# Four graph layers on one core: edge slots per destination node, a gradient computed beside its product, and collecting stages joined with the layers after them

### Which function is being tuned?

```python
h = jnp.maximum(_layernorm(x, axis=-1), 0.0)
x = x + _L0_gnn_ref(h, ..., src, dst)       # gradient of a two-layer graph network, times J.T
h = jnp.maximum(_layernorm(x, axis=-1), 0.0)
x = x + _L1_gnn_ref(h, edge_index, edge_attr_4, edge_attr_32, ...)   # per-edge product, then self interaction
h = jnp.maximum(_layernorm(x, axis=-1), 0.0)
x = x + _L2_gnn_ref(h, L2_gnn_W, L2_gnn_b, src, dst)                 # mean of neighbours
h = jnp.maximum(_layernorm(x, axis=-1), 0.0)
x = x + _L3_gnn_ref(h, edge_index, Wq, Wk, Wv, Wo)                   # attention over edges
```

```python
deg_out = jax.ops.segment_sum(ones, src, num_segments=N)
deg_inv = 1.0 / jnp.clip(deg_out, 1.0)
def H_total(y):
    h = jnp.tanh(_gcn_left(y, W1, b1, src, dst, deg_inv, N))
    out = _gcn_left(h, W2, b2, src, dst, deg_inv, N)
    return jnp.sum(deg_out[:, None] * out)
dH = jax.grad(H_total)(x)
return dH @ J.T
```

### Which lines change?

Five things change. (1) The windows are fetched as destinations only; for each node the place of its first edge is counted from them, and 64 sources are fetched for each node. Slots beyond the node's degree get the number 1,000,000 added. A node with over 64 edges sends the whole kernel to its general path. (2) The keys need no destinations, so `edge_keys` is shorter. (3) In the build the one-hot rows for a window are 128 + 100 columns instead of 128 + 200, each window takes two products over 64 partitions and 100 columns instead of one over 128 partitions and 200 columns, the banks are read in another order, and VectorE evicts units 4 and 10 of 16 instead of unit 6. (4) `hamilton_rows` is gone; `gradient_stream` does its work for each block of 256 nodes beside the next block's products. The coefficient that it multiplied in is applied in the split behind it. (5) `product_collect` and `attention_finish` work on groups of 4 gathered columns while later ones are gathered, and carry the self interaction, the norm and the split, or the output layer and the store.

```diff
+SLOTS = WCAP // WD
+OUTSIDE = 1e6
...
             pool.wait_ge(started, 1)
             for k in range(WG):
-                for e, ids in enumerate(("srcq", "dstq")):
-                    pool.indirect_dma_start(out=got[:, k, e, :], out_offset=None, in_=a[ids],
-                                            in_offset=bass.IndirectOffsetOnAxis(ap=winix[:, k:k + 1], axis=0)
+                pool.indirect_dma_start(out=got[:, 0, k, :], out_offset=None, in_=a["dstq"],
+                                        in_offset=bass.IndirectOffsetOnAxis(ap=winix[:, k:k + 1], axis=0)).then_inc(ranged, 16)
+            pool.wait_ge(found, 1)
+            for k in range(WG):
+                for e in range(WD):
+                    pool.indirect_dma_start(out=slots[:, k, e, :], out_offset=None, in_=a["srcq"],
+                                            in_offset=bass.IndirectOffsetOnAxis(ap=nodeix[:, k, e:e + 1], axis=0)
                                             ).then_inc(fetched[k // K], 16)
...
-            v.tensor_scalar(winix[:, :], cnt[:, :], float(HEAD), None, ALU.mult).then_inc(started, 1)
-            with dve.Fori(FIRST, ROUND) as i:
+            link(v.tensor_scalar(base[:, :], cnt[:, :], float(HEAD), None, ALU.mult))
+            v.tensor_copy(winix[:, :], base[:, :]).then_inc(started, 1)
+            with dve.Fori(FIRST, SECOND) as i:
+                round_of_two(i)
+            dve.wait_ge(ranged, 16 * WG)
+            for e in range(WD + 1):
+                link(v.tensor_scalar(lims[:, :], lim[:, :], float(e), None, ALU.add))
+                count_lower(lambda at: got[:, 0, at, 0:WCAP if e else HEAD], WCAP if e else HEAD, lims, below[:, e, :])
+            for e in range(WD):
+                link(v.tensor_tensor(deg[:, :, e], below[:, e + 1, :], below[:, e, :], ALU.subtract))
+                link(v.tensor_tensor(begin[:, :, e], base[:, :], below[:, e, :], ALU.add))
+            v.tensor_copy(nodeix[:, :, :], begin[:, :, :]).then_inc(found, 1)
+            link(v.tensor_reduce(most[:, :], deg[:, :, :].rearrange("p k e -> p (k e)"), AX, ALU.max))
+            link(v.tensor_scalar(m["bad"][:, 3:4], most[:, :], SLOTS + 0.5, None, ALU.is_gt))
+            with dve.Fori(SECOND, PLAIN) as i:
+                round_of_two(i)
+            for g in range(WG // K):
+                at = slice(g * K, g * K + K)
+                dve.wait_ge(fetched[g], 32 * K)
+                if g >= 2:
+                    dve.wait_ge(turned, K * (g - 1))
+                link(v.tensor_tensor(over[:, :, :], m["iota"][:, None, 0:SLOTS].to_broadcast([P, K * WD, SLOTS]),
+                                     deg[:, at, :].rearrange("p k e -> p (k e)")[:, :, None].to_broadcast([P, K * WD, SLOTS]), ALU.is_ge))
+                v.scalar_tensor_tensor(flt[:, g % 2, :, :].rearrange("p k (e c) -> p (k e) c", e=WD), over[:, :, :], OUTSIDE,
+                                       slots[:, at, :, :].rearrange("p k e c -> p (k e) c"), ALU.mult, ALU.add).then_inc(floated, 1)
+                with dve.Fori(PLAIN + g * SPAN, PLAIN + (g + 1) * SPAN) as i:
+                    round_of_two(i)
+            with dve.Fori(PLAIN + WG // K * SPAN, ROUND) as i:
...
+def product_collect(nc, m, a, parts):
...
+            for g in range(NG):
+                at = slice(g * GC, g * GC + GC)
+                x, h, to = m["X"][:, at, :], m["H"][:, at, :], parts[:, at, :]
+                dve.wait_ge(got[g], 16 * GC)
+                dve.wait_ge(mixed, g + 1)
+                link(v.scalar_tensor_tensor(new[:, :, :], psO[g % 2][:, 0:GC * D].rearrange("p (c f) -> p c f", c=GC), SI_SCALE,
+                                            m["agg"][:, at, :], ALU.mult, ALU.add))
+                link(v.tensor_tensor(x, x, new[:, :, :], ALU.add))
+                link(v.tensor_reduce(mu[:, :], x, AX, ALU.add))
+                link(v.tensor_scalar(mu[:, :], mu[:, :], 1.0 / D, None, ALU.mult))
+                link(v.tensor_tensor(new[:, :, :], x, mu[:, :, None].to_broadcast(wide), ALU.subtract))
+                link(v.tensor_tensor(sq[:, :, :], new[:, :, :], new[:, :, :], ALU.mult))
+                link(v.tensor_reduce(var[:, :], sq[:, :, :], AX, ALU.add))
+                v.tensor_scalar(var[:, :], var[:, :], 1.0 / D, EPS, ALU.mult, ALU.add).then_inc(spread, 1)
+                dve.wait_ge(rooted, g + 1)
+                link(v.reciprocal(dev[:, :], dev[:, :]))
+                link(v.tensor_tensor(new[:, :, :], new[:, :, :], dev[:, :, None].to_broadcast(wide), ALU.mult))
+                link(v.tensor_scalar(h, new[:, :, :], 0.0, None, ALU.max))
+                link(v.tensor_copy(sq[:, :, :], h))
+                for k in range(3):
+                    piece = to[:, :, D * k:D * (k + 1)]
+                    if k < 2:
+                        link(v.tensor_copy(piece, sq[:, :, :]))
+                        link(v.tensor_tensor(sq[:, :, :], sq[:, :, :], piece, ALU.subtract))
+                    else:
+                        v.tensor_copy(piece, sq[:, :, :]).then_inc(split, 1)
+            dve.wait_ge(split, NG)
...
+            for j in range(NB):
+                pool.indirect_dma_start(out=m["agg"][:, j, :], out_offset=None, in_=m["SC"],
+                                        in_offset=bass.IndirectOffsetOnAxis(ap=m["ixEnd"][:, j:j + 1], axis=0)).then_inc(got[j // GC], 16)
+            for g in range(NG):
+                pool.wait_ge(got[g], 16 * GC)
...
+def attention_finish(nc, m, a, out, name):
...
+            for k in range(5):
+                sp.wait_ge(added, (k + 1) * (NG // 5))
+                at = slice(k * (NB // 5), (k + 1) * (NB // 5))
+                sp.dma_start(to[:, at, :], m["X"][:, at, :]).then_inc(stored, 16)
+            sp.wait_ge(stored, 80)
...
+            def scale(g):
+                at = slice(g * GC, g * GC + GC)
+                dve.wait_ge(got[g], 16 * GC)
+                link(v.tensor_scalar(den[:, :], rows[:, at, D], 1e-6, None, ALU.add))
+                link(v.reciprocal(den[:, :], den[:, :]))
+                v.tensor_tensor(m["agg"][:, at, :], rows[:, at, 0:D], den[:, :, None].to_broadcast([P, GC, D]), ALU.mult).then_inc(scaled, 1)
+
+            def add(g):
+                at = slice(g * GC, g * GC + GC)
+                dve.wait_ge(mixed, g + 1)
+                link(v.tensor_tensor(m["H"][:, at, :], m["H"][:, at, :], psO[g % 2][:, 0:GC * D].rearrange("p (c f) -> p c f", c=GC), ALU.add))
+                v.tensor_tensor(m["X"][:, at, :], m["X"][:, at, :], m["H"][:, at, :], ALU.add).then_inc(added, 1)
+            for g in range(NG):
+                scale(g)
+                dve.wait_ge(scaled, g + 1)
+                if g >= 1:
+                    add(g - 1)
+            add(NG - 1)
...
-            link(v.scalar_tensor_tensor(m["key1"][:, :], lo, -float(P), src, ALU.mult, ALU.add))
-            link(v.tensor_copy(src, lo))
-            link(v.tensor_scalar(lo, dst, -(WD - 1) / 2.0, None, ALU.add))
-            link(v.tensor_tensor(lo, lo, lo, ALU.mult))
-            link(v.tensor_scalar(lo, lo, (WD / 2.0) ** 2, None, ALU.is_lt))
-            link(v.tensor_tensor(dst, dst, lo, ALU.mult))
-            link(v.tensor_scalar(lo, lo, -1000.0, 1000.0, ALU.mult, ALU.add))
-            link(v.tensor_tensor(dst, dst, lo, ALU.add))
-            link(v.scalar_tensor_tensor(m["key2"][:, :], src, float(WD), dst, ALU.mult, ALU.add))
+            link(v.scalar_tensor_tensor(m["key1"][:, :], lo, -float(P), src[:, :], ALU.mult, ALU.add))
+            link(v.tensor_copy(m["key2"][:, :], lo))
...
-    G, UNIT, LEN = BW // WB, WB // 2, NB * WD
+    G, UNIT = BW // WB, WB // 2
     UNITS = 2 * G
-    MINE = (6,)
+    MINE = (4, 10)
...
-        line = ph.sb("line", [P, LEN], BF16)
         pairs = ph.sb("pairs", [P, 2, 2, BW, 2], BF16)
         hp = ph.sb("hp", [P, 2, WB, P], BF16)
-        hm = ph.sb("hm", [P, 2, WB, LEN], BF16)
+        hm = ph.sb("hm", [P, 2, WB, NB], BF16)
         blk = ph.sb("blk", [P, 2, NB, DB], BF16)
-        ps = [ph.ps(f"ps{u}", [P, UNIT, 256]) for u in range(2)]
-        names = ("lines", "dv", "hot", "made", "put")
-        lines, dv, hot, made, put = (ph.sem(k) for k in names)
+        ps = [ph.ps(f"ps{u}", [P, WD, UNIT, P]) for u in range(2)]
...
-                        ps[j % 2][:, :, 0:LEN].rearrange("p w (s d) -> p w s d", s=NB)).then_inc(kept[j % 2], 1)
+                        ps[j % 2][:, :, :, 0:NB].rearrange("p d w s -> p w s d")).then_inc(kept[j % 2], 1)
...
-                        one_hots(v, line, hp[:, r, :, :], pairs[:, b, 0, steps, :], P)
-                        one_hots(v, line, hm[:, r, :, :], pairs[:, b, 1, steps, :], LEN).then_inc(hot, 1)
+                        one_hots(v, m["iotab"], hp[:, r, :, :], pairs[:, b, 0, steps, :], P)
+                        one_hots(v, m["iotab"], hm[:, r, :, :], pairs[:, b, 1, steps, :], NB).then_inc(hot, 1)
...
-                                last = nc.tensor.matmul(ps[u][:, w, 0:LEN], hp[:, g % 2, s, :], hm[:, g % 2, s, :], start=True, stop=True)
```

(159 more changed lines are left out.)

338 lines of the change are left out of this document (225 added, 113 removed).

### What did one profiled run look like?

How to read it: one execution, slowest core, us unless ns; L and a number is a source line. 1 busy time by engine, 2 the same in 40 slices (tenths; PEclk the granted TensorE clock), 3 DMA queues, 4 the chain that set the end, 5 groups by cost and what they waited for, 6 DMA issues and landing times. The chain is left out here.

```text
span 13727.2 us, 163422 instructions
## 1 busy us (share of the span) xinstructions
PE 5893.7 (43%) x57044; PEld 4287.3 (31%) x57044; DVE 8510.5 (62%) x11740; ACT 3038.4 (22%) x3370; POOL 6915.7 (50%) x7014
## 2 busy tenths in 40 slices
PE   4365649989974555555555552573000000000000
PEld 3344438879972222222222221553000000000000
DVE  8899988854457999999999994322222222222221
ACT  0188860025541111111111110000111111111111
POOL 4131000000007777777777774013777777777775
PEclk9889979989987888888888886897555555555555
DMA  5156559968861111111111110896222222222221
GB/s 231 45 239 258 251 228 413 414 250 303 312 238 35 44 40 39 39 39 39 39 39 39 39 39 18 339 415 241 56 53 52 52 57 52 52 57 53 52 53 29
DMA packets 511329, 1814.99 MB, mean 132 GB/s; under 512 B 163060, under 2 KB 246930, under 8 KB 470418
## 3 DMA queue, kind: packets, MB, share of 16 engines
q1 hardware_dynamic: 261122, 1525.85, 28.6%
q0 software_dynamic: 224928, 175.95, 7.7%
q10 hardware_dynamic: 25200, 112.25, 2.0%
HBM read 1300.81 MB, written 512.67 MB: 132 GB/s over the span
## 5 line engine op out<-in xcount | busy, mean ns | idle before, releaser
L868 POOL DMA_INDIRECT fp_g<-HT,fp_ix x3224 | 3198.4, 992 | 3119.2 <-DMA fp_ix<-src 2122.9
L868 POOL DMA_INDIRECT atf_g<-KV,atf_ix x3224 | 3042.1, 944 | 983.2 <-issue 983.2
L1495 PE MATMUL fp_psW<-fp_v,fp_hid 128*128 128x512 f32 x3224 | 1811.6, 645 | 1842.7 <-DVE fp_p L1565 1837.5
L1908 PE MATMUL acf_psT<-ident,acf_pad 128*128 128x128 f32 x3 | 0.9, 438 | 4071.8 <-DVE acf_pad L1869 4071.8
L1814 DVE TENSOR_TENSOR atf_prod<-atf_qo,atf_g 128x1664 f32<-128x1664 f32 x62 | 117.3, 1891 | 2109.8 <-DMA atf_g<-KV,atf_ix 2109.8
L1495 PEld LDWEIGHTS fp_psW<-fp_v,fp_hid 128*128 128x128 f32 x3224 | 583.5, 202 | 2299.7 <-issue 1696.1
L1908 PEld LDWEIGHTS acf_psT<-ident,acf_pad 128*128 128x128 f32 x3 | 0.5, 211 | 4072.3 <-DVE acf_pad L1869 4072.3
L2132 ACT CAST ba_blk<-ba_ps 128x1600 bf16<-128x1600 f32 x750 | 1098.8, 1561 | 319.0 <-PE ba_ps L2182 316.1
L1565 DVE TENSOR_TENSOR fp_p<-fp_psW,fp_vp 128x256 f32<-128x256 f32 x2418 | 1040.4, 485 | 0.0
L2182 PE MATMUL ba_ps<-ba_hm,ba_hp 128*128 128x200 bf16 x6400 | 770.4, 273 | 518.1 <-DVE ba_hm L2013 212.8
L1548 DVE TENSOR_REDUCE fp_pq<-fp_p 128x128 f32<-128x1024 f32 x806 | 973.7, 1208 | 0.0
(11 more groups left out here) (371 smaller groups left out, 11680.6 us busy)
## 6 DMA issues: line engine op xcount, KB each, us to landing
F<-ba_blk SPq DMA_DIRECT2D x50, 6400.0 KB, 16.7
d_tiles<-F SPq DMA_DIRECT2D x500, 640.0 KB, 6.4
tp_tiles<-F SPq DMA_DIRECT2D x250, 1280.0 KB, 6.4
ms_tiles<-F SPq DMA_DIRECT2D x500, 640.0 KB, 14.8
SC<-atf_rows ACTq DMA_DIRECT2D x62, 884.0 KB
EX<-hw_zero SPq DMA_DIRECT2D x64, 806.0 KB
fp_ef<-in_efT SPq DMA_DIRECT2D x62, 832.0 KB, 4.5
fp_g<-HT,fp_ix POOLq DMA_INDIRECT x3224
```

The lines of the kernel that those rows point to most:

```text
L868: pool.indirect_dma_start(out=g[:, b, c, :], out_offset=None, in_=table, in_offset=bass.IndirectOffsetOnAxis(ap=ix[:, b, c:c + 1], axis=0) ...
L1495: nc.tensor.matmul(two, hid[:, k, h * P:(h + 1) * P], v2[:, :, :].rearrange("p r w -> p (r w)"), start=True, stop=False)
```

### How fast was the old version?

| Stretch of the trace (us from the start of the span) | What runs | Length, us |
|---|---|---|
| about 75 to 560 | counting by source, windows fetched | 485 |
| about 595 to 675 | keys from the windows (VectorE 9.9 of 10 us busy) | 80 |
| about 685 to 1988 | build of the matrix | 1303 |
| about 2050 to 2855 | first product and degree sums | 805 |
| about 2855 to 2950 | gradient: tanh and small products | 95 |
| about 8400 to 8527 | collecting after the product layer (its last 127 us of gathers) | 127 |
| about 8527 to 8637 | self interaction, norm, split | 110 |
| about 13540 to 13662 | collecting after the attention | 122 |
| about 13662 to 13727 | denominators, output layer, store | 65 |

### What happened to the run time?

Change in run time: -2.4%.

Four runs each gave a median of 13431.08 us (13429.0 to 13449.81) against 13779.37 us (13730.84 to 13799.42). The ratio is 0.9755, with a 95% interval of 0.9728 to 0.9783: faster by 2.4%, about 348 us.

What follows compares the result with a forecast made beforehand. The build was taken to be bound by VectorE (74.09 of 75 us busy). Terms -155 - 41 + 50 - 80 - 94 - 55 = -375 us take 13788 to about 13413 us; predicted 13415 us, range 13330 to 13520.

Steps and rivals of the forecast that it cites:

- Build, forecast -155: Build: halving the wide one-hot lowers VectorE to 21.7 us, ScalarE to 21.9; 23 us per block, 50 x 3.1 = 155 us off.
- the second eviction given to VectorE: Build: puts 1.8 us per block back on VectorE and leaves ScalarE 14 x 1.561 = 21.9 us.
- TensorE stays below the limit: Build: 256 products per block at 51 ns each, from the transposed stage, make 13 us, below the other engines.
- The rival: Build: half-height products cost about 130 ns, weight load not hidden; build grows by 375, kernel about 13940 us; slower 0.02.
- Counting, forecast +50: Counting stage: ten comparisons and ten reductions of 128 columns and five rounds of slot masks on VectorE add 50 us.
- Keys, forecast -41: Keys before the build: six passes of 6.8 us become two or so, about 41 us off.
- Gradient, forecast -80: Gradient stage (95 us) disappears; its TensorE work joins a stream limited by DMA; 15 us left for it, 80 off.
- The 15 us set aside: Gradient: allowance for its TensorE work, about 1 us per block at the full clock, moved into the DMA-limited stream.
- Collecting, forecast -94 and -55: Product collect: 137 us with the group chain in place of 127 + 110, 94 off; attention tail 65 to about 10, 55 off.

### Why was the prediction right, and which terms of it were off?

**The cause of the gain.** The forecast was 13415 us; the kernel took 13431.08 us, against 13779.37 us before. The gain is a sum of three kinds of work: collecting stages joined with what follows them, a build with less VectorE work, and a gradient stage that is gone. With only the two collecting stages put back the kernel took 13533.17 us; the two stretches were 96.4 and 54.8 us longer, and this is the largest part. With only the old build put back it took 13489.13 us, and the build was 105 to 107 us longer. The gradient stage is gone: from the last first-layer product to the transposed product the traces have 119.5 us before and 28.4 us after, 91 us less, while the product stage itself stayed at 792.1 us.

**Build, forecast -155, measured -107 us. This step failed in its size.** It said that VectorE would fall from 26.1 to 21.7 us per block, that ScalarE would need 14 x 1.561 = 21.9 us, and that both together would give 23. The first part held: the wide one-hot fell from 1816 to 983 ns, and VectorE's operations add up to 21.8 us. (The 26.1 us leave out the copies that the text names; with them it is 26.6, from which 21.7 follows.) Two things were wrong. The starting point was a sum of mean durations, but the stage of before ran at 1278.8 / 50 = 25.6 us per block: 26 of the 48 us missing. And the second eviction given to VectorE was booked as relief for ScalarE, which is the new limit. It relieves nothing: ScalarE evicts a unit every 1.44 us, and each hand-over makes it wait 1.47 us, 146.1 us in all, because only two PSUM buffers go round and VectorE's eviction takes 1.82 us. ScalarE's evictions (20.4 us) and waits (2.95 us) make 23.3 us per block, measured 23.4. With all evictions on ScalarE the build took 1146.3 us, 23 to 25 us less. The Trainium skill, TensorEngine Tiling (Array Packing), section PSUM Bottleneck, says that copies out of PSUM may become the limit once TensorE is faster, and advises both ScalarE and VectorE for them. Here the copies became the limit when VectorE's work shrank, not through a faster TensorE; on who should make them the measurement decides, and VectorE's share costs 23 to 25 us.

**TensorE stays below the limit: right, for another reason.** The forecast took 51 ns per product from a stage at the full clock. In the new build the granted clock was 0.50 (1.2 GHz). Full-height products of 100 columns started 83 ns apart at that clock in the counting stage, and yet 16 half-height ones took 0.85 us with starts 38 ns apart. With both products of a window over all 128 partitions the clock was 1.00, 16 took 0.87 us and the build 1182.8 us. The two half-height products of a window, on the upper and lower partitions, behave as if they overlapped, which makes good the lower clock; no run tests the overlap by itself. The same page, section Key Properties, says that different tiles can load weights and multiply in parallel; the 38 ns agree. The rival, a product of 130 ns whose weight load shows and a kernel of 13940 us, did not come (its 12,800 products would be 1664 us, not the 1675 it gave).

**Counting, forecast +50, measured +69 us.** The comparisons, sums and masks on VectorE, forecast at 50 us, add up to 48. Most of the rest was left out: VectorE first waits 15.7 us for the destination gathers, which ten rounds of one-hots don't cover.

```profile
L643 DVE TENSOR_SCALAR hw_lims<-hw_lim 128x50 f32<-128x50 f32 x3 | 0.6, 190 | 15.7 <-DMA hw_got<-in_dstq,hw_winix 15.6
L604 DVE TENSOR_TENSOR hw_lower<-hw_got,hw_lims 128x1280 bf16<-128x1280 int32 x10 | 14.9, 1492 | 0.3
L605 DVE TENSOR_REDUCE hw_below<-hw_lower 128x10 f32<-128x1280 bf16 x10 | 14.9, 1486 | 0.3
```

**Keys, forecast -41, measured -67 us.** The passes did save 41 us, but not as the forecast had it: six passes of 6.8 us become one and two of 3.5 us go, while the six become two that it named would be 27 us. Missed was the store before them: two tables were stored after the last count (at 560 to 580 us VectorE was busy for 1.64 of 20 us and TensorE not at all, at 226 GB/s), while the one table now goes out beside the last counts, at 540 to 580 us with VectorE 20.00 of 20 us busy. The two misses around the count nearly cancel, by luck: +19 and -26 us.

**Gradient, forecast -80, measured -88 us** (with 3 us more ahead of the stage). That DMA bounds the product stage was right, and more so than booked. The 15 us set aside weren't needed: the gradient's products take 1.13 us of each block of 15.8 us, mostly out of time in which TensorE waited for tiles: its busy time rose by 27.4 us over 750 us of the stage, and its wait for tiles fell from 60.3 to 28.8 us.

**Collecting, forecast -94 and -55, measured -97 and -55 us.** The total came out; its working has slips (17 operations at 0.3 us are 5.1 and not 5.5 us, and 127 + 110 - 137 is 100 and not 94). The forecast said that after the product layer VectorE's 17 small operations for four gathered columns set the pace, at 5.5 us, a little behind the gathers at 1.25 us each. They do, at 5.06 us. VectorE starts 10.7 us late, behind the first product of the layer, whose weights are still being loaded, then works through its 25 groups without a pause for data, and ends 9 us after the last gather starts; 13 us more pass until the mean layer's first product. After the attention the gathers set the pace, and one group and the last store, 12 us in all, remain behind the last one.

**What the single trace pair hides.** The profiled spans differ by 279 us and the medians by 348. The difference is in the two edge passes, whose code is the same: 4250.3 against 4193.8 us, and 4030.9 against 4023.3. Four kernels with the changed code in these passes, run at another time, had 4190 to 4192 and 4023 to 4024 us. Stage by stage without them the change is worth 343 us.

**What was luck.** The forecast of the gain was 375 us. Its terms missed by +48 us (build), +19 (counting), -26 (keys), -8 (gradient) and -3 us (collecting), which partly cancel. That gain was subtracted from a median of 13788 us, 59 us above the profiled execution that its rows come from. So the 16 us between 13415 and 13431 say less than the terms do.

### What carries over to other kernels?

When work is taken off the engine that bounds a stage, size the gain by the next engine's real cadence (evictions of one engine in a row, last end less first start, divided by their number) and not by mean durations. Before sharing PSUM evictions between two engines over two buffers, count what a hand-over costs: here 1.47 us of waiting for 1.44 us of work saved. A dense layer, a norm or a store that follows 100 gathers at 1.25 us each can ride along with them at little cost (9 us behind the last gather here), and so can small products in a stream that DMA bounds.

### What did the runs show of the hardware that was not expected?

In the build the granted TensorE clock followed the height of the products, not their number or TensorE's busy time: 0.50 with 64 partitions (620.12 of 1100 us busy) and 1.00 with 128 (641.20 of 1100 us), in the same loop with the same 12,800 products of 100 columns. Full height alone does not bring the full clock: in the counting stage, at 580 to 600 us, 167 full-height products in 20 us ran at 0.50. The Trainium skill, TensorE: Matmul & The Clock Gate, Part 1, describes a gate that goes by how busy TensorE has been. Two levels of clock agree with these rows; the busy times of the two builds do not tell them apart. Half-height products that alternate between the lower and upper partitions started one per 38 ns at 1.2 GHz, where full-height ones of the same 100 columns started one per 83 ns at that clock and one per 44 ns at 2.4 GHz.
